# Scores ahead of the transposed scores, one gate matmul a slot later, and ScalarE's long copies cut in two

### Which function is being tuned?

```python
# layer 0, 16 heads of 16 features
attn = softmax(einsum('bhid,bhjd->bhij', q, k) / sqrt(HD))
coh  = sigmoid(tanh(concat(x, cond) @ Wc1.T + bc1) @ Wc2.T + bc2).transpose(0, 2, 1)
mod  = attn * coh[..., None]
mod  = mod / (mod.sum(-1) + 1e-8)
mod  = (1 - fi) * mod + fi * fa
out  = einsum('bhij,bhjd->bhid', mod, v) ... @ Wout.T + bout
# layer 1: a rotation of x; layer 2: each row through the 2 of 8 experts that its gate picks
# layer 3
x = x + attention(rmsnorm(x, t))                       # 16 heads again
n = rmsnorm(x, t)
x = x + (silu(n @ gate_w.T) * (n @ hid_w.T)) @ out_w.T
```

### Which lines change?

1. In both phases TensorE's scores of a slot are issued ahead of the transposed scores, not behind.
2. In phase C the eighth gate matmul of a sequence, with its ScalarE and VectorE work, moves from slot 7 to slot 8, the first half's maxima from slot 9 to slot 10, and the first four matmuls of the down projection wait for four of the products instead of for all eight.
3. The ScalarE copy of the maxima (24 partitions, eight heads of 256) becomes two copies of four heads, in two successive slots, and `m_cut` is set by the second.
4. In phase A the rounding of K (two blocks, each of two activations) goes one block to slot 0 and one to slot 1.

```diff
@@ TensorE, phase A and likewise phase C @@
                 for h in range(H):
+                    if i.has(0):
+                        scores(A, i, h)
                     if i.has(-1):
                         turned(A, i.at(-1), h)
-                    if i.has(0):
-                        scores(A, i, h)
...
@@ TensorE, phase C @@
-                    if h in (2, 4, 6, 7) and i.has(-3):
-                        m = {2: 4, 4: 5, 6: 6, 7: 7}[h]
+                    if h in (2, 4, 6, 8) and i.has(-3):
+                        m = h // 2 + 3
                         pe.wait_ge(act_done, (i.n - 3) * HB + m - int(alone(i)))
                         gate_up(i.at(-3), m, gu_bank(i, m))
...
-                    if h == 9 and i.has(0):
+                    if h == 10 and i.has(0):
...
                         maxima(C, i, 0, LO_BANK)
                     if h in (9, 10, 11, 12) and i.has(-3):
                         if h == 9:
-                            pe.wait_ge(act_done, (i.n - 2) * HB)
+                            pe.wait_ge(act_done, (i.n - 2) * HB - 4)
                             if i.has(-2):
                                 pe.wait_ge(C.pv_read, i.n * 2 - 2)
+                        if h == 10:
+                            pe.wait_ge(act_done, (i.n - 2) * HB)
...
@@ ScalarE @@
-            def maxima_cut(a, r, hf, b):
-                act.wait_ge(a.mt_made, r.n * 2 + hf + 1)
-                go(Qst[r.par][QROWS:SROWS, 8 * hf:8 * hf + 8, :],
-                   ps[QROWS:SROWS, b, 0:S].unsqueeze(1).to_broadcast([MROWS, 8, S]), ACT.Copy).then_inc(a.m_cut, 1)
+            def maxima_cut(a, r, hf, b, piece):
+
+                lo = 8 * hf + 4 * piece
+                if piece == 0:
+                    act.wait_ge(a.mt_made, r.n * 2 + hf + 1)
+                ins = go(Qst[r.par][QROWS:SROWS, lo:lo + 4, :],
+                         ps[QROWS:SROWS, b, 0:S].unsqueeze(1).to_broadcast([MROWS, 4, S]), ACT.Copy)
+                if piece:
+                    ins.then_inc(a.m_cut, 1)
...
@@ ScalarE, phase A; in high() the blocks of K and the waits follow the new argument @@
-                    if h == 0 and i.has(1) and i.past(1):
-                        high(A, i.at(1), 1, bias0)
+                    if h in (0, 1) and i.has(1) and i.past(1):
+                        high(A, i.at(1), 1, bias0, (h,))
...
-                    if h == 3 and i.has(-1):
-                        maxima_cut(A, i.at(-1), 1, HI_BANK)
+                    if h in (3, 4) and i.has(-1):
+                        maxima_cut(A, i.at(-1), 1, HI_BANK, h - 3)
...
-                    if h == 12 and i.has(0):
-                        maxima_cut(A, i, 0, LO_BANK)
+                    if h in (12, 13) and i.has(0):
+                        maxima_cut(A, i, 0, LO_BANK, h - 12)
                     if h == 12 and i.has(-2):
                         act.wait_ge(gmax_off, i.n - 1)
                         go(gw[:, :, :].rearrange("p a e -> p (a e)"), gl[:, :, :].rearrange("p a e -> p (a e)"),
...
@@ ScalarE, phase C; VectorE's gated() moves likewise @@
-                    if h == (3 if i.is_(1) else 1) and i.has(-1):
-                        maxima_cut(C, i.at(-1), 1, HI_BANK)
-                    if h in (0, 2, 4, 6, 7) and i.has(-3):
-                        m = {0: 3, 2: 4, 4: 5, 6: 6, 7: 7}[h]
+                    first = 3 if i.is_(1) else 1
+                    if h in (first, first + 1) and i.has(-1):
+                        maxima_cut(C, i.at(-1), 1, HI_BANK, h - first)
+                    if h in (0, 2, 4, 6, 8) and i.has(-3):
+                        m = h // 2 + 3
                         gate_half(i.at(-3), m, gu_bank(i, m))
...
-                    if h == 9 and i.has(0):
-                        maxima_cut(C, i, 0, LO_BANK)
+                    if h in (10, 11) and i.has(0):
+                        maxima_cut(C, i, 0, LO_BANK, h - 10)
```

More of the change, by code:

```diff
@@ L1205, in phase_c @@
                 for h in range(H):
+                    if i.has(0):
+                        scores(C, i, h)
                     if i.has(-1):
                         turned(C, i.at(-1), h)
-                    if i.has(0):
-                        scores(C, i, h)
                     between(h)
@@ L1217, in _, with high @@
             go = nc.scalar.activation
[L1219 to L1224, removed]
+            def high(a, r, w, bias, blocks=(0, 1)):
+                if 0 in blocks:
+                    act.wait_ge(a.k_made if w else a.q_made, r.n + 1)
+                    if r.past(1):
+                        act.wait_ge(a.low_cut, r.n * 2 - w)
+                        act.wait_ge(a.parts_out[w], r.n * 16)
                 b = HI_BANK if w or a is C else LO_BANK
@@ L1229, in high @@
                     return
-                for m in range(KB):
+                for m in blocks:
                     go(parts[:, w, 0, m, :], bank(b, m), ACT.Identity, bias=bias(2 * w + m))
                     last = go(rest[:, w, m, :], bank(b, m), ACT.Identity, bias=bias(2 * w + m))
-                last.then_inc(a.high_cut, 1)
+                if 1 in blocks:
+                    last.then_inc(a.high_cut, 1)
             def bias0(k):
```

### What did one profiled run look like?

The page is one execution under the profiler, slowest core; times in us unless marked ns, Lnnn a source line. Parts: engine busy times, 40 slices in busy tenths (PEclk is TensorE's granted clock), DMA queues, the critical chain, the costliest instruction groups (busy, mean ns, idle before and its releaser), DMA issues.

```text
span 1847.8 us, 30997 instructions
## 1 busy us (share of the span) xinstructions
PE 1636.4 (89%) x9842; PEld 1265.3 (68%) x9843; DVE 838.4 (45%) x1934; ACT 781.0 (42%) x1581; POOL 521.8 (28%) x833
## 2 busy tenths in 40 slices
PE   5789989988759999999999846899989999999997
PEld 3456656656448888888888723677767777777766
DVE  6768868778730000000000034555555555555533
ACT  1466666666512222222222224554444454544431
POOL 2335544555430000000000044334324334332000
PEclk7999999999969999999999967999999999999999
DMA  5555545545522112122122144233322322332100
GB/s 166 176 139 141 138 113 141 134 126 145 182 99 88 54 68 82 34 88 69 53 82 85 34 114 117 76 78 79 86 71 78 86 78 78 86 85 68 36 10 13
DMA packets 130760, 169.94 MB, mean 92 GB/s; under 512 B 15041, under 2 KB 106961, under 8 KB 129873
## 3 DMA queue, kind: packets, MB, share of 16 engines
q1 hardware_dynamic: 108352, 118.41, 23.9%
q0 software_dynamic: 12496, 40.64, 6.6%
q10 hardware_dynamic: 9792, 9.44, 1.4%
HBM read 108.65 MB, written 55.59 MB: 89 GB/s over the span
## 4 chain that ended last, share of the span: by engine, by line
PE 70%; DVE 9%; issue 7%; DMA 6%; ACT 4%; SPq 2%; POOL 1%; ACTq 0%; DVEq 0%; POOLq 0%
PE ps L1069 14%; PE ps L1094 11%; PE ps L1078 7%; PE ps L1060 6%; PE ps L1174 6%; PE ps L763 6%; PE ps L882 5%; PE ps L868 4%; PE ps L858 3%; DMA Qst<-qk_parts 2%; PE ps L897 2%; PE ps L917 2%; PE ps L1158 2%; DVE mx L1549 1%; DMA qk_parts<-parts 1%
## 5 line engine op out<-in xcount | busy, mean ns | idle before, releaser
L1549 DVE TENSOR_REDUCE mx<-ps 128x2 f32<-128x512 f32 x512 | 349.0, 689 | 187.0 <-PE ps L858 163.2
L1256 ACT ACTIVATE pr<-ps 128x512 f32<-128x512 f32 x512 | 296.3, 599 | 98.9 <-PE ps L868 87.0
L1094 PE MATMUL ps<-xnT,ew 128*128 128x256 f32 x1024 | 250.0, 389 | 34.8 <-DVE hid L1755 20.6
L1069 PE MATMUL ps<-hid,ew 128*128 128x256 f32 x1152 | 255.3, 380 | 1.4 <-ACT hid L1331 1.2
L1736 DVE TENSOR_TENSOR ey<-ps,eb 128x512 f32<-128x512 f32 x36 | 24.9, 692 | 498.9 <-PE ps L1078 498.9
L858 PE MATMUL ps<-Kst,Qst 96*128 96x256 bf16 x1024 | 201.5, 280 | 46.1 <-DMA Qst<-qk_parts 24.7
L1094 PEld LDWEIGHTS ps<-xnT,ew 128*128 128x128 f32 x1024 | 186.7, 192 | 77.0 <-DVE hid L1755 30.1
L1069 PEld LDWEIGHTS ps<-hid,ew 128*128 128x128 f32 x1152 | 216.4, 190 | 30.5 <-ACT hid L1331 3.0
L868 PE MATMUL ps<-Qst,Kst 120*128 120x256 bf16 x1024 | 199.3, 276 | 29.1 <-ACT pr L1256 27.2
L868 PEld LDWEIGHTS ps<-Qst,Kst 120*128 120x128 bf16 x1024 | 88.1, 99 | 112.9 <-ACT pr L1256 41.2
L858 PEld LDWEIGHTS ps<-Kst,Qst 96*128 96x128 bf16 x1024 | 97.2, 99 | 74.3 <-DVE mx L1549 27.2
(11 more groups left out here) (235 smaller groups left out, 2211.2 us busy)
## 6 DMA issues: line engine op xcount, KB each, us to landing
qk_parts<-parts SPq DMA_DIRECT2D x64, 384.0 KB, 2.7
Kst<-qk_parts SPq DMA_DIRECT2D x64, 192.0 KB
Qst<-qk_parts SPq DMA_DIRECT2D x64, 192.0 KB
ex<-expert_in SPq DMA_DIRECT2D x37, 256.0 KB, 2.7
expert_out<-ey ACTq DMA_DIRECT2D x36, 256.0 KB, 2.1
Kst<-qk_parts SPq DMA_DIRECT2D x64, 128.0 KB
Qst<-qk_parts SPq DMA_DIRECT2D x64, 128.0 KB
ew<-in_W POOLq DMA_DIRECT2D x16, 512.0 KB, 5.9
```

Of the source, the lines that this page charges most:

```text
L1069: last = mm(bank(2 + m, 0), w2[:, k, m * P:m * P + P], hid[:, 0, k, :], start=k == 0, stop=k == MB - 1)
L1094: last = mm(bank(b, u), Wgu[:, k, lo:lo + P], n2T[:, k, :], start=k == 0, stop=k == KB - 1)
L1256: go(pr[:, h % 8, :, :].rearrange("p a s -> p (a s)"), bank(T_BANK + h % 2), ACT.Exp, scale=SCALE).then_inc(a.exp_done, 1)
L1549: v.reduce_max(mx[:, :, h], two(S_BANK + h % 2), axis=AX).then_inc(a.s_max, 1)
```

### How long did it take before?

| | |
|---|---|
| time, median of 3 | 1853.58 us (1851.56 to 1854.56) |
| the profiled execution's own time | 1849.3 us, its span 1847.8 us |
| mean granted TensorE clock | 0.963 of full speed |
| busy: TensorE, its weight loads | 1636.4 us (89%), 1265.3 us (68%) |
| busy: VectorE, ScalarE, GpSimd | 838.4 us (45%), 781.0 us (42%), 521.8 us (28%) |
| chain that ended last, by engine | PE 70%; DVE 9%; issue 7%; DMA 6%; ACT 4% |
| TensorE waiting before transposed scores for exponentials (L868 <- ACT pr) | 27.2 us, 37 times |
| TensorE waiting before scores for maxima (L858 <- DVE mx) | 21.1 us, 29 times |
| TensorE waiting before gate matmuls for products (L1094 <- DVE hid) | 20.6 us, 31 times |

### Faster or slower?

Run time went up by 0.89%.

The changed kernel takes 1871.77 us (median of six runs, 1861.80 to 1872.62) where the kernel before takes 1852.57 us in the same comparisons: a ratio of 1.0089, 95% interval 1.0063 to 1.0115, about 19 us slower. The profiled execution took 1868.72 us.

A forecast was written before the change was run, and what follows sets the result against it. TensorE, 89% busy, was taken to bound both attention phases, so only its waits could move: +21 us in phase A, about -10 us and 1 us off the tail in phase C, sum +10 us, giving 1863 us, range 1851 to 1874.

The forecast's parts named there:

- That stall: Phase A, fourteenth slot's matmul: TensorE stalls some 2.3 us for the first-half copy's second piece; net about +1.2 us an image.
- later waits: Phase A: TensorE passes waits of 0.72 us for the maxima and some 0.2 us for V without stopping.
- the forecast's 21 us: Phase A: the net +1.2 us and the rank matmuls' +0.3 us an image make +21 us over 14 images.
- The rank matmuls: Phase A, slots 3 and 4: second piece 0.7 us later, rank matmuls wait longer, scores fill part of earlier stall: +0.3 us.
- Phase C (layer 3): Last phase, gate matmuls: -0.75 us over 13 images, about -10 us, and 1 us off the tail.
- The eighth gate matmul's 0.95 us wait: Phase C: this wait for VectorE's product is gone when the matmul comes a slot later.
- The sixth: Phase C, sixth gate matmul: waits 0.17 us behind the long copy and will wait about 0.2 us more.
- The 1 us that the forecast took off the tail: End of the last phase: 1 us less, beside about -10 us over 13 images.
- The other side: Slack before the next image swallows phase A's stall, scores ahead hide the rest, only phase C counts: 1843 us; faster 0.17.

### Why was the prediction right, and where it was wrong?

The kernel became slower because the second piece of one copy came too late, and the runs show it from both sides. In phase A, which does layers 0 and 1 sequence by sequence in 16 slots, ScalarE's copy of the row maxima of the first eight heads was cut in two, and the second piece stood in slot 13, behind the gate's exponential, which waits for VectorE, and behind head 13's exponential. TensorE's matmuls behind slot 14 need the bank that this copy reads. With the two pieces back to back in slot 12 and all else as changed, the kernel took 1842.29 us where it took 1871.77 us: 29 us hang on the place of one instruction. With nothing but this cut, one piece in slot 12 and one in slot 13, the kernel before went from 1852.34 to 1880.66 us, 28 us. The rest of the change is a gain: without that place it is 10 us faster than before.

Point by point:

- **That stall, step right.** It was forecast at 2.3 us a sequence from the rows of ScalarE and of the gate's exponential, with 0.9 us of later waits taken back, net 1.2 us; 2.3 less 0.9 is 1.4, so that sum was some 3 us short over 14 sequences. Measured: 31.8 us over 15 waits, 14 of them of 2.1 to 2.3 us. With this cut alone the idle time of phase A grew by 16.4 us, 1.17 us for each of 14 sequences, though its waits grew by 33.6 us, 2.4 us for each: the later waits for maxima and for V gave back 0.8 us of this, other waits the rest. So the wait and its later relief came as forecast, but that the net is so close to 1.2 us is luck, a slip in the sum beside a relief larger than the forecast's 0.9 us. The Trainium skill, page "TensorE: Matmul & The Clock Gate", section "Architectural detail", says that ScalarE's and VectorE's queues are strictly first in, first out; the trace agrees: the second piece, whose input had stood in its bank since before 417.15, started at 419.83, behind the two exponentials.
- **What the stall does to the clock, missing from the sum.** The forecast held that the change can only move TensorE's waits, because TensorE is 89% busy; that is the share of the whole kernel, and in phase A it was 80% (429.9 of 534.7 us). So it counted the wait and nothing behind it. In a sequence whose matmul waited 2.11 us, the granted clock fell to 0.50 some 1.4 us after the matmuls had resumed, for 3.4 us, and 13 instructions ran there where 23 ran at full clock after another stall. Ten of the 14 stalls of over 2 us had such a stretch at their end. Over phase A TensorE was busy 439.5 us instead of 429.9 us for the same matmuls. That is 9.6 us beside the 17.2 us of new idle time, and about the distance between the 1863 us forecast and the 1872 us measured; the idle time came out some 4 us under the forecast's 21 us, and phase C gave some 3 us less than forecast. The size has a margin: without the stall the busy time of phase A was 428.0 us with both pieces in slot 12, 432.7 us with both copies whole and 429.7 us with the scores' order and phase C's later work alone, always at a mean clock of 0.94 where the changed kernel had 0.91. So the stall costs some 7 to 11 us of slower matmuls.
- **The rank matmuls, about right.** They reuse the bank that the copy of the other eight heads' maxima reads, and the cut of that copy into slots 3 and 4 was forecast at 0.3 us a sequence. Their wait went from 3.9 to 16.9 us in all, and the waits for exponentials from 21.4 to 12.9 us. With this copy whole and the scores ahead of the transposed scores, the two were 6.5 and 14.4 us, so most of the second came from the order, as forecast. Making this copy whole, where the other had been mended, gave 3 us by the medians, 0.2 us a sequence, a size that the intervals don't settle.
- **Phase C (layer 3), mechanism right, size off.** The eighth gate matmul's 0.95 us wait went, as forecast. The sixth was to wait 0.2 us longer and did not (0.15 us after 0.17 us). So a sequence went from 43.57 to 42.68 us between its output matmuls, 0.89 us rather than the forecast 0.75 us. Yet phase C as a whole gave 8.1 us and not 11. Eleven distances between output matmuls became 0.9 to 1.2 us shorter, 10.3 us in all. One became 1.3 us longer (50.83 to 52.15 us, at a mean granted clock of 0.90 instead of 0.93), and the time up to the first output matmul grew by 0.8 us, with a wait of 1.50 us for a copy cut in two where the whole copy made TensorE wait 0.70 us. The 1 us that the forecast took off the tail, from no row, did not come: from the last output matmul to the end it is 38.1 us before and 38.2 us after.
- **The pair was undervalued.** The pair is the scores ahead of the transposed scores in both phases, and phase C's eighth gate matmul and first-half maxima a slot later. Alone it makes the kernel 22 us faster (1830.46 us), 18 us of that in phase C, where I had put some 11 us down to the late gate with the cut copies and nothing down to the order of the scores. In phase C the gate matmuls' waits for products fell from 20.6 to 9.5 us and the waits for exponentials from 5.9 to 0.9 us; the two parts of the pair were not run apart. The cut copies of phase C and K's rounding in two pieces take 8.7 us of the gain back, by the phases of the profiled executions some 6.5 us in phase C, which has the copies, and 2.9 us in phase A, which has the rounding.
- **The other side.** The rival was that slack before the next sequence would swallow the stall, for 1843 us. With this cut alone it swallowed 1.2 us of each 2.4 us, about half. With the pieces in slot 12 the kernel does take 1842 us, with phase A 1.6 us longer and phase C 9.2 us shorter than before; but that the rest of the change is worth what the rival gave it is partly luck, as it is what a gain of 22 us and losses of 12 us leave.

The steps from run to run, which add up to the measured time by construction: 1852.3 us, less 21.9 for the pair, plus 8.7 for K's rounding and phase C's copies in pieces, plus 3.1 for the cut in slots 3 and 4, plus 29.5 for the place of the other second piece, is 1871.7 us.

### What carries over to other kernels?

Before an instruction is cut in two to let others in between, look at who waits for the last piece, and at everything that the engine's order then puts ahead of it: one short activation there that itself waits for another engine, and the exponential behind it, held the second piece of a 1.87 us copy back by 1.66 us (418.17 to 419.83 us in one sequence), and TensorE stood still for 2.1 to 2.3 us, sequence after sequence. When several changes come together, run the parts apart: here a gain of 22 us lay under a loss of 41 us. And price a new stall of TensorE with its clock too, in idle time and in slower matmuls, by the busy time of the same matmuls.

### What did the runs show of the hardware that was not expected?

A stall of TensorE of about 2.1 us, in a phase in which it is busy some 80% of the time, was followed by 3.4 us at a granted clock of half in one sequence and by none in the next, whose stall was 2.2 us; ten of 14 such stalls had one. In phase A the same matmuls took 9.6 us longer with them. Cutting the copy of 24 partitions by 2048 elements in two costs hardly anything while the pieces stand back to back: together they took 1.93 us, the whole 1.87 us, though a piece alone takes 1.02 us.
